# Scan step: the score accumulated in SBUF, the reciprocal issued first, the key a tensor_scalar

## What was changed

The score's destination moves from a column of the PSUM bank to a column of a small SBUF tile. The reciprocal is issued ahead of the score's reduction instead of behind it, and the key's wait (`own.written(scored)`) is now for the score's reduction instead of for the reciprocal, in the steps that compute a score. The key is a `tensor_scalar` with two scalars (`rz` and the shift) of the SBUF score, instead of a `scalar_tensor_tensor` of the PSUM score. The arithmetic is the same.

```diff
+        score = early("score", [KEYS, 2])
...
-        score = [b[:, KEYS + 1:KEYS + 2] for b in step_banks]
...
                 dve.wait_ge(s["e_ready"], n + 1)
                 rz, raw_n = rz_row[:, n % 4:n % 4 + 1], raw[:, n % 4:n % 4 + 1]
+                scored = own.count(nc.vector.reciprocal(rz, z_row[b]))
                 e = by_slot(e_row[b])
                 if n + 1 < STEPS:
-                    own.count(nc.vector.tensor_tensor_reduce(
-                        by_slot(terms[:, 0, :]), row(m, u + 1), e, 1.0, 0.0, ALU.mult, ALU.add, score[b]))
-                scored = own.count(nc.vector.reciprocal(rz, z_row[b]))
+                    scored = own.count(nc.vector.tensor_tensor_reduce(
+                        by_slot(terms[:, 0, :]), row(m, u + 1), e, 1.0, 0.0, ALU.mult, ALU.add, score[:, b:b + 1]))
...
                     own.written(scored)
-                    nc.vector.scalar_tensor_tensor(key_block(m)[:, u, u + 1:u + 2], score[b], rz,
-                                                   shift[:, 1 - b:2 - b], ALU.mult, ALU.max).then_inc(s["max_ready"], 1)
+                    nc.vector.tensor_scalar(key_block(m)[:, u, u + 1:u + 2], score[:, b:b + 1], rz, shift[:, 1 - b:2 - b],
+                                            ALU.mult, ALU.max).then_inc(s["max_ready"], 1)
```

## The program it belongs to

```python
def step(buf, q_i):                       # buf: the last 64 values
    ki = jnp.concatenate([buf, jnp.zeros((B, 1, D), feature.dtype)], axis=1)
    scores = jnp.einsum('bwd,d->bw', q_i[:, None, :] * ki, w2_w) + w2_b[0]
    alpha = jax.nn.softmax(scores, axis=1)
    v_i = jnp.einsum('bwd,bw->bd', ki, alpha)
    new_buf = jnp.concatenate([buf[:, 1:, :], v_i[:, None, :]], axis=1)
    return (new_buf, v_i)
qs = jnp.transpose(q_local[:, W:, :], (1, 0, 2))      # 448 steps
_, vs = jax.lax.scan(step, init_buf, qs)
...
x = x + attention(layernorm(x)); x = x + moe_block(layernorm(x))
```

## Where the time went without the edit

| | |
|---|---|
| time, median of 3 runs | 735.34 us (735.22 to 736.29) |
| the profiled execution's own time | 735.13 us |
| its span, slowest core (all cores) | 733.3 us (732.2 to 733.3) |
| busy in the span | DVE 668.0, PE 596.4, ACT 508.3, POOL 312.8 us |
| busy from 200 to 300 us | DVE 99.94, PE 76.90, ACT 75.08, POOL 48.27 us |
| busy from 473 to 600 us | DVE 106.69, PE 117.63, ACT 75.90, POOL 41.35 us |
| `k_scores` at L997 | 447 times, from 21.2 to 472.8 us, 204/206/207 ns (min/median/max) |
| accumulator read into PSUM behind L984 | 447 times, 129 ns |
| idle of ACT before L708, until `k_scores` L997 | 62.2 us, 206 times |

### Its profile

One profiled execution on the slowest core, in us unless ns is written; L12 is line 12 of the kernel. 1 busy time (PEld: TensorE's weight loads), 2 busy tenths in 40 slices (PEclk: granted clock), 3 DMA queues, 4 the chain that ended last, 5 costly groups with the idle time before them and its releaser, 6 DMA issues.

```text
span 733.3 us, 17725 instructions; the slowest of 8 cores (732.2 to 733.3 us)
## 1 busy us (share of the span) xinstructions
PE 596.4 (81%) x3991; PEld 476.2 (65%) x3991; DVE 668.0 (91%) x5456; ACT 508.3 (69%) x2194; POOL 312.8 (43%) x589
## 2 busy tenths in 40 slices
PE   4455556888885688988568898769999999999996
PEld 2343334666663466666346666558999999998986
DVE  2899999999999999999999999968888888888866
ACT  2788777777777777777777777734775775675742
POOL 2444453757663255775435577417224224225001
PEclk9999999999999999999999999988999999999998
DMA  4122217000000000000000000000000000000000
GB/s 105 37 67 73 59 30 245 1 3 1 2 2 2 2 1 2 2 2 2 1 2 2 2 2 1 2 1 0 2 1 1 1 1 2 1 1 1 2 1 15
DMA packets 5815, 12.50 MB, mean 17 GB/s; under 512 B 976, under 2 KB 2640, under 8 KB 5584
## 3 DMA queue, kind: packets, MB, share of 16 engines
q1 hardware_dynamic: 5712, 11.37, 5.7%
HBM read 11.10 MB, written 0.26 MB: 15 GB/s over the span
## 4 chain that ended last, share of the span: by engine, by line
DVE 59%; PE 34%; POOL 3%; issue 2%; ACT 1%; DMA 0%; POOLq 0%; DVEq 0%; ACTq 0%
DVE k_scores L997 10%; DVE terms L1005 10%; DVE terms L984 10%; PE bank L1275 9%; PE bank L1578 7%; DVE coeffs L1010 7%; DVE terms L968 7%; PE bank L1605 6%; DVE bank L984 4%; DVE rz_row L986 3%; DVE terms L992 3%; PE bank L1618 2%; PE bank L1619 2%; PE bank L1436 2%; PE bank L1532 2%
## 5 line engine op out<-in xcount | busy, mean ns | idle before, releaser
L1368 PE MATMUL bank<-base_scores,raw 32*32 32x31 f32 (+15 forms) x896 | 131.4, 231 | 102.2 <-DVE raw L992 87.8
L708 ACT ACTIVATE bank<-k_scores,shift 32x32 f32<-32x32 f32 x448 | 139.9, 312 | 83.4 <-DVE k_scores L997 62.2
L1368 PEld LDWEIGHTS bank<-base_scores,raw 32*32 32x32 f32 x896 | 79.1, 135 | 177.1 <-DVE raw L992 160.5
L715 ACT ACTIVATE k_scores<-bank,rz_row 32x31 f32<-32x31 f32 (+1 forms) x448 | 116.9, 261 | 13.4 <-PE bank L1368 8.4
L1005 DVE CUSTOM_DVE_ANT_0 terms<-k_scores,bank,rz_row 32x32 f32<-32x32 f32 x446 | 111.3, 250 | 0.6 <-ACT k_scores L715 0.4
L997 DVE SCALAR_TENSOR_TENSOR k_scores<-bank,rz_row,shift 32x1 f32<-32x1 f32 x447 | 92.1, 206 | 0.0
L984 DVE CUSTOM_DVE_ANT_0 terms<-k_scores,bank 32x32 f32<-32x32 f32 x447 | 88.3, 198 | 0.4 <-ACT bank L708 0.4
L1010 DVE TENSOR_SCALAR coeffs<-raw,rz_row 32x1 f32<-32x1 f32 x448 | 88.3, 197 | 0.1
L968 DVE CUSTOM_DVE_ANT_0 terms<-k_scores,bank 32x32 f32<-32x32 f32 x447 | 84.7, 189 | 0.0
L986 DVE RECIPROCAL rz_row<-bank 32x1 f32<-32x1 f32 x448 | 83.7, 187 | 0.3 <-ACT bank L708 0.3
L445 POOL TENSOR_TENSOR vm<-vm 128x256 f32<-128x256 f32 (+1 forms) x32 | 19.2, 599 | 132.6 <-DVE vm L1108 131.4
(11 more groups left out here) (253 smaller groups left out, 1738.2 us busy)
## 6 DMA issues: line engine op xcount, KB each, us to landing
wraw<-in_wsplit SPq DMA_DIRECT2D x21, 256.0 KB, 2.8
wo<-in_wo SPq DMA_DIRECT2D x1, 4096.0 KB, 16.6
rows<-in_rows SPq DMA_DIRECT2D x1, 320.0 KB, 5.6
xs<-in_x SPq DMA_DIRECT2D x1, 256.0 KB, 3.1
w<-in_w SPq DMA_DIRECT2D x1, 256.0 KB, 5.8
out<-probs SPq DMA_DIRECT2D x2, 128.0 KB, 1.8
attn_rows<-in_attn_rows SPq DMA_DIRECT2D x1, 128.0 KB, 4.3
wsel<-in_wsel SPq DMA_DIRECT2D x1, 128.0 KB, 4.3
```

The costliest lines, as they stand in the source:

```text
L708: nc.scalar.activation(by_slot(e_row[n % 2]), row(m, u), ACT.Exp, bias=shift[:, n % 2:n % 2 + 1], scale=-1.0, accum_out=z_row[n % 2]).then ...
L715: nc.scalar.activation(key_block(m)[:, u, after(u):], column_bank[:, 0:ROWS - after(u)], ACT.Identity, scale=rz_row[:, n % 4:n % 4 + 1]).t ...
L1368: nc.tensor.matmul(column_bank[:, 0:ROWS - after(u)], raw[:, n % 4:n % 4 + 1].to_broadcast([KEYS, KEYS]), base_scores[:, m % 2, after(u):R ...
```

## Expected

The prediction took the serial scan's ring of 447 keys, about 1.01 us each, as the bound. Saving 0.04 us per key gives 18 us, less about one for side work: 735.3 - 17 = 718 us, range 709 to 733.

## Measured

The edit hardly moved the run time (+0.19%).

The changed kernel takes 737.28 us (median of 20 runs, 736.64 the fastest) against 735.79 us before, a ratio of 1.0019 with a 95% interval of 1.0012 to 1.0026. By that ratio it is slower by some 1.4 us, where 718 us was forecast. (Two of its 20 runs, at 755.98 and 757.7 us, were slow ones, with two cores some 20 us behind the others, and are not in the ratio.)

The account below looks back on a forecast made before the run.

Parts of the forecast that it names:

- The scan is a ring: In the serial scan, each step's next reduction waits for ScalarE's exponential, which follows the key; one step takes 0.99 us.
- The key can start at 0.31 instead of 0.35 us: From a scan step's first instruction to its key: reciprocal first and score read into SBUF save 0.03 to 0.04 us.
- The rival, by which the key is held by a late result of that read: Score's accumulator result seen 0.09 us after its read, not 0.04: key at 0.37, about 744 us; slower given 0.06.
- The order gives this: In each scan step, reciprocal first, reduction 0.08 us later, then raw's product and accumulator read, lets the key start at 0.31.
- The key as a `tensor_scalar` costs 197 ns: The scan's key should cost what the coefficients' instruction does, 197 ns instead of 206, saving 0.01 us more.
- an arc that the forecast had called untouched: The 0.64 us from key to next reduction, which includes ScalarE's exponential, was said not to be touched.
- The strongest way to slower: In the scan, the key waits last for the score; a late accumulator result gives about 744 us; slower given 0.06.
- The size of the gain without the key's price: Over the scan, 0.04 us times 447 is 18 us, less about one for steps held by TensorE's or ScalarE's side work.

## Looking back

### Why the prediction was wrong

The main cause of the outcome: the change made the key start earlier and last longer, by nearly the same. The key is the instruction on which ScalarE's next exponential waits, 447 times in a serial scan. The new order and the score in SBUF brought its start from 0.358 to 0.309 us after the step begins, as means of all steps. Its new form, a `tensor_scalar` with two per-partition scalars, takes 259 ns where the `scalar_tensor_tensor` took 206, and ScalarE starts 0.297 us after the key's start instead of 0.245. With the new form alone, on the kernel before, the kernel took 760.4 us against 735.4, 25 us or 0.056 us a key. With the second scalar alone replaced by an immediate, all else as changed (the floor left out of the key), it took 717.7 us. So the new order and place gain some 18 us, the two-scalar key takes some 20 us back, and the measured 737.3 us is what is left.

Point by point:

- *The scan is a ring (reduction, key, exponential, reduction), not a full VectorE.* Right, with little to spare. VectorE's records covered 99.94 of 100 us from 200 to 300 us before the change and 99.98 after it. But in an ordinary step the instruction that waits for the exponentials starts 0.19 us after the one in front of it, where another instruction started after 0.13, and the 27 steps with one more VectorE instruction are only 0.06 us longer than the others, though it takes 0.12. So VectorE waits about 0.06 us of each step. With the key alone made shorter, by the immediate, the scan from first to last key went from 453.2 us in the changed kernel to 433.9.
- *The key can start at 0.31 instead of 0.35 us.* Right, and a little more: the step read for the forecast had 0.35, but the mean of all steps was 0.358 before and is 0.309 now. The accumulator read of the score took 0.07 us into SBUF where it took 0.13 into PSUM, and the key started 0.03 us after it ended. The rival, by which the key is held by a late result of that read, did not come true.
- *The order gives this.* Only with the SBUF score. With the order alone the key started at 0.37 us and the kernel took 738.9 us. With the SBUF score alone the key started at 0.32 us in the old order, because the reciprocal, which runs at the same time as the score's accumulator read, fell from 187 to 151 ns when that read went to SBUF. The forecast took the 0.18 us of the reciprocal as its own length, when part of it hung on where its neighbour wrote.
- *The key as a `tensor_scalar` costs 197 ns, as that of the coefficients does, so 0.01 us less.* This is the step that failed. The coefficients' instruction multiplies by one scalar per partition; the key multiplies by one and takes the maximum with another. Priced from a row with the same name but one scalar operand less, the term was -0.01 us; it was +0.05 in the record, and +0.05 from the key's start to the exponential's, an arc that the forecast had called untouched. The run with the immediate shows the operand, and not the second operation, to be the cost: 199 ns.
- *The strongest way to slower.* It was sought in the accumulator's latency and not in the new instruction, whose form, with two per-partition scalars, stood in none of the rows read for the forecast.
- *The size of the gain without the key's price, 0.04 us a step less 1 us for side work on TensorE and ScalarE.* With the one-scalar key of 199 ns the kernel took 717.7 us, where 718 was forecast with a key of 197 ns. That is partly luck, as two errors cancel. A quiet step became about 0.06 us shorter (1.00 to 0.94), not 0.04, which would be some 25 us. But side work took back far more than 1 us: the exponential was late behind other work on ScalarE 44 times, 8.8 us in all, against 17 times and 1.9 us before, mostly behind a copy of 0.34 us. That run also lacks the key's floor, so it is a measurement of the mechanism and not of the change.

What the old form would have met in the new place was not foreseen either. With the score in SBUF and the key a `scalar_tensor_tensor` of score and shift, both in SBUF, the kernel took 770.7 us: a key that met GpSimd's 1.89 us multiplication lasted 1.29 us and ended 0.02 us behind it. With one of its two tensors in PSUM no key was over 205 ns, and the kernel took 718.1 us. The Trainium skill, page "SBUF — State Buffer", section "Who interferes with whom", has it that a VectorE instruction with two SBUF inputs contends with a GpSimd instruction that reads SBUF, and not with one that only writes. The traces agree in part. On the core that was read, all 87 keys over 0.25 us ended within 0.02 us of the end of a GpSimd `tensor_tensor`, and with the score alone moved to SBUF a key that began under GpSimd's memset took 0.21 us and ended 0.08 before it. But a GpSimd `tensor_scalar` of 0.86 us, in place on 128x256 values in SBUF, reads SBUF too, and the key kept its 0.20 us under it in all 24 places of the 8 cores. Here the measurement decides: every long key ended with a `tensor_tensor` of GpSimd, and reading SBUF alone was not enough to hold one. (Nor did GpSimd's smallest `tensor_tensor` there, 16x1 and about 0.55 us long, hold the key, in 24 of 24 places.) So the `tensor_scalar` does buy something: it takes the shift as a scalar and not as a second tensor, and pays 53 ns each time, where the other form pays 125 ns on average (330 mean less 205 median).

Open: the part of the average step (0.973 us with the one-scalar key, when quiet steps take 0.94) that late exponentials and the steps with one more instruction don't account for, and why GpSimd's `tensor_scalar` did not hold the key. Not tried: a key that has both the right floor and one tensor in PSUM, with the score in SBUF.

### What to carry to other kernels

Where one small instruction is on a serial ring, price it from a row with the same operands and not only the same name: a second per-partition scalar made a 32x1 `tensor_scalar` 258 ns where it is 199 with an immediate in its place. Moving an operand from PSUM to SBUF shortens accumulator reads, but if it leaves a VectorE instruction with two SBUF tensors, look at what GpSimd does meanwhile (here the longest key went from 207 to 2184 ns), and read the maximum of the line's durations beside the median. A busy share of 99.9% from overlapping records did not mean that the engine was the limit; compare the distance from start to start in front of the instruction that waits (0.19 us here) with that in front of one that does not (0.13). When a total comes out as forecast, check its terms as well: here 717.7 us hid a larger gain and a larger loss.

### What the runs showed of the hardware that was not expected

- A 32x1 fp32 `tensor_scalar` took 197 to 199 ns with one per-partition scalar (with one operation or with two) and 258 ns with two; 264 with the tensor in PSUM. With two the next instruction also started later: 0.19 us after the key's start instead of 0.12.
- A VectorE `scalar_tensor_tensor` of 32x1 with both tensors in SBUF took 205 ns at the median and up to 2143 while GpSimd ran a `tensor_tensor`; under GpSimd's `tensor_scalar` of 128x256 it stayed at 0.20 us. With either tensor in PSUM it took 208 ns at most.
- An accumulator read of 32x1 took 71 ns into SBUF and 129 into PSUM, and the neighbour that ran with the PSUM one was longer: the reciprocal 187 ns instead of 151 to 154, or, in the new order, the product behind it 212 instead of 170, and that product's own accumulator read 106 instead of 71.
